# Layer-1 attention: products with the values ahead of the next scores on TensorE

## The diff under test

In each turn of the loop TensorE's products with the values of the step before now stand ahead of the next step's scores. Everything else, the waits and the buffers too, is as it was.

```diff
         qk(0)
         for s in range(512 + 1):
             hp = s // 64
+            if s >= 1:
+                av(s - 1)
             if s + 1 < 512:
                 qk(s + 1)
-            if s >= 1:
-                av(s - 1)
             if s < 512 and hp + 1 < NP:
```

## The program it belongs to

```python
q = heads(x @ Wq + bq)
k = heads(x @ Wk + bk)
v = heads(x @ Wv + bv)
scores = jnp.einsum('bhid,bhjd->bhij', q, k) / jnp.sqrt(jnp.float32(dk))
...
bias = rel_emb[:, rel_idx]
attn = jax.nn.softmax(scores + bias[None], axis=-1)
out = jnp.einsum('bhij,bhjd->bhid', attn, v)
```

## The kernel as it stood

| what | value |
|---|---|
| median of 3 runs (lowest, highest) | 2774.31 us (2762.27, 3067.01) |
| the profiled execution's own time | 2755.23 us |
| its span (slowest of 8 cores, 2732.2 to 2753.7) | 2753.7 us |
| PE busy | 2182.3 us, 79% of the span |
| VectorE (DVE) busy | 1159.5 us, 42% |
| ScalarE (ACT) busy | 893.2 us, 32% |
| the stretch 836 to 1566 us: PE, DVE, ACT busy | 600.25, 487.20, 519.26 us of 730.00 |
| the same stretch: granted TensorE clock | 0.93 of full speed |

### Its profile

The page is one execution under the profiler, slowest core; times in us unless marked ns, Lnnn a source line. Parts: engine busy times, 40 slices in busy tenths (PEclk is TensorE's granted clock), DMA queues, the critical chain, the costliest instruction groups (busy, mean ns, idle before and its releaser), DMA issues.

```text
span 2753.7 us, 31735 instructions; the slowest of 8 cores (2732.2 to 2753.7 us)
## 1 busy us (share of the span) xinstructions
PE 2182.3 (79%) x10626; PEld 937.3 (34%) x10626; DVE 1159.5 (42%) x2045; ACT 893.2 (32%) x1141; POOL 198.6 (7%) x181
## 2 busy tenths in 40 slices
PE   1699656565696888888888699999679769869889
PEld 0244333333441222222222144444334324324334
DVE  4570443444337666666666512213223213213223
ACT  1135333333334777777777511010110110100110
POOL 0000211111006000000000100000000000000000
PEclk9999887778797999999999899999889989989999
DMA  7125110113034201110000163110232132242233
GB/s 171 33 41 83 40 39 32 35 36 69 31 68 139 46 1 38 38 38 16 23 31 1 22 94 54 24 31 1 44 49 31 31 62 31 31 61 31 31 54 123
DMA packets 99355, 127.37 MB, mean 46 GB/s; under 512 B 21888, under 2 KB 71680, under 8 KB 99072
## 3 DMA queue, kind: packets, MB, share of 16 engines
q0 software_dynamic: 82192, 63.19, 15.9%
q1 hardware_dynamic: 17008, 62.16, 6.5%
HBM read 171.47 MB, written 17.05 MB: 68 GB/s over the span
## 4 chain that ended last, share of the span: by engine, by line
PE 65%; ACT 13%; issue 8%; DVE 8%; DMA 6%; POOL 1%; DVEq 0%; ACTq 0%; SPq 0%; POOLq 0%
PE ps L705 25%; PE ps L717 12%; ACT arena L866 10%; PE ps L632 5%; PE ps L425 4%; DMA arena<-up_w 4%; PE ps L534 3%; PE ps L525 3%; PE ps L621 3%; PE ps L402 2%; PE ps L607 2%; PE ps L655 2%; PE ps L551 2%; DVE arena L1178 2%; DVE arena L1147 1%
## 5 line engine op out<-in xcount | busy, mean ns | idle before, releaser
L705 PE MATMUL ps<-arena 128*128 128x512 bf16 x3072 | 692.1, 389 | 158.1 <-DMA arena<-up_w 144.0
L866 ACT ACTIVATE arena<-ps 128x1024 bf16<-128x1024 f32 x512 | 518.0, 1024 | 209.8 <-PE ps L621 196.0
L705 PEld LDWEIGHTS ps<-arena 128*128 128x128 bf16 x3072 | 306.1, 100 | 542.9 <-issue 198.6
L1178 DVE TENSOR_TENSOR arena<-arena 128x1024 bf16<-128x1024 bf16 x512 | 375.5, 740 | 235.9 <-ACT arena L866 234.9
L783 ACT ACTIVATE arena<-ps 128x512 bf16<-128x512 f32 x192 | 114.7, 597 | 991.0 <-PE ps L705 991.0
L632 PE MATMUL ps<-arena 128*65 128x512 bf16 x1024 | 331.0, 406 | 109.3 <-DVE arena L1147 58.9
L717 PE MATMUL ps<-arena 128*128 128x512 bf16 x1536 | 332.5, 379 | 0.0
L1202 DVE TENSOR_TENSOR arena<-arena,ps 128x512 bf16<-128x512 bf16 x128 | 88.0, 688 | 458.3 <-PE ps L705 458.3
L621 PE MATMUL ps<-arena 64*128 64x512 bf16 x1024 | 209.5, 406 | 11.4 <-DVE arena L1139 8.4
L1215 DVE TENSOR_TENSOR arena<-arena,ps 128x512 f32<-128x512 f32 x192 | 132.0, 688 | 197.4 <-PE ps L717 197.4
L717 PEld LDWEIGHTS ps<-arena 128*128 128x128 bf16 x1536 | 150.3, 98 | 181.2
(11 more groups left out here) (138 smaller groups left out, 1586.9 us busy)
## 6 DMA issues: line engine op xcount, KB each, us to landing
arena<-x SPq DMA_DIRECT2D x32, 512.0 KB, 4.0
arena<-erel_d SPq DMA_DIRECT2D x16, 992.0 KB, 8.9
x_d<-arena SPq DMA_DIRECT2D x16, 512.0 KB, 2.6
arena<-x_d SPq DMA_DIRECT2D x16, 512.0 KB, 13.9
arena<-cmb_d POOLq DMA_DIRECT2D x16, 512.0 KB, 5.1
arena<-gate_w POOLq DMA_DIRECT2D x16, 512.0 KB, 7.7
arena<-up_w POOLq DMA_DIRECT2D x16, 512.0 KB, 9.5
arena<-down_w POOLq DMA_DIRECT2D x16, 512.0 KB, 11.1
```

Of the source, the lines that this page charges most:

```text
L705: m = e.matmul(bank(2 * (i % 3) + which), w[:, ci, (k % 2) * 128:(k % 2 + 1) * 128], xnT[:, ci, tb * 512:(tb + 1) * 512], start=(ci == 0), ...
L866: e.activation(attn[s % 4], ps[:, (s % 2) * 1024:(s % 2) * 1024 + 1024], AF.Exp).then_inc(a_ex, 1)
L1178: e.tensor_tensor(av_, av_, est[hp % 2][:, :, f0:f0 + 512], ALU.mult).then_inc(d_bm, 1)
```

## Expected

The prediction took a two-step chain through ScalarE, VectorE and TensorE to bound the loop: 768 us plus 131 us at the blocks, about 899 instead of 727, 172 us more, giving 2945 us, range 2865 to 3040.

## Timing with the edit

Change in run time: +8.0%.

With the change the kernel takes 2986.83 us (median of 3 runs, 2983.5 to 2987.01), against 2774.31 us. The ratio is 1.0798, with a 95% interval of 1.0746 to 1.085: slower. Ratios and their intervals here compare the fast runs alone and medians take in all, so a ratio isn't the quotient of the two medians beside it.

The account below looks back on a forecast made before the run.

Parts of the forecast that it names:

- The ring: Loop: exponential, VectorE's product, value products, scores, next exponential; 3.0 us for two steps, 1.5 a step, 768 us in all.
- undisturbed step: Loop step away from places such as block starts; taken as 1.08 us before the change, ScalarE and TensorE nearly full.
- One step less of scores is ready to cover the disturbances: Loop: disturbances such as block starts stay, with less cover; 32 blocks times 4.1 us, 131 us.
- the stalls of the 32 blocks: Block starts about 2.4 us each, slow matmuls, output scaling and evacuations some 1.7 us; 131 us in all.
- The disturbances vanish in a longer loop: Rival: slack on every engine absorbs 0.34 us a step; nearer 1.4 us a step, about 2780 us; within 2%: 0.05.
- The granted clock: Loop's new gaps: a lower clock would lengthen the chain beyond the sum; unpriced, so the range reaches further up.

## Looking back

### Why the prediction was right, and which term was too small

**The main cause.** The kernel lost 212.5 us because the next scores were put behind products with the values that wait for VectorE. That closed a ring over two steps: exponential 1.02 us, VectorE's product 0.69, two value products and the scores on TensorE 0.52 and 0.39, with the hand-overs 3.04 us, so 1.52 us a step instead of 1.09. Over 512 steps these 0.43 us are 220 us; the loop grew by 216 us on the slowest cores (726.7 to 943.0) and by 226 by the mean of the eight, so all else in it came out nearly even. With the values of two steps back ahead of the scores, the same order on TensorE but no wait for a product only just begun, the kernel took 2754.72 us, 0.9933 of the kernel before beside it (0.9885 to 0.998). So the wait costs, not the order.

**The ring, forecast at 3.0 us for two steps, measured 3.04.** It was put together from durations of the old trace, where no such ring existed: every piece was there, but the products with the values of step s-1 stood behind the scores of step s+1, so only the exponential lay between scores of the same banks. One reading was off by a little: the prediction took an undisturbed step of before as 1.08 us, five exponentials' 5.38 us divided by five; from start to start it is 1.09. The ring's composition was tested by shrinking one piece. With VectorE's product cut to half of its columns the product fell by 0.27 us, and two undisturbed steps of the changed kernel by 0.27 (3.04 to 2.77); the kernel took 2913.24 us, 73.6 less. In the old order the same cut left two undisturbed steps at 2.18 us, though that kernel gained 47 us (2761.54 to 2714.51) at the places where VectorE is late. The product of half the columns didn't take half the time: 0.425 against 0.692 us. An estimate from these two sizes is that some 0.16 us don't depend on the size (2 x 0.425 - 0.692). The Trainium skill, "VectorE: DVE Perf Modes", section on the TRN2 errata, gives for a bf16 copy a measured fixed term of about 150 cycles at 0.96 GHz, which is 0.156 us; the estimate from these traces agrees.

**"One step less of scores is ready to cover the disturbances": right in kind, too small in size.** The prediction gave the stalls of the 32 blocks 131 us beside the ring's 768, 899 us for the loop; the loop measured 943.0. Of the 44 us missed, 10 are the ring (778 instead of 768), and 34 are this term: 165 us instead of 131. Both misses lie on the same side, so the time inside the stated range owes nothing to errors that cancel. Blocks in the middle of the loop lose 28.9 - 16 x 1.52 = 4.6 us each, against 4.1 forecast; the first head pair takes 129.8 us where a later one takes 115.7, and the sum left out that its own share of stalls (110.4 against 88.8 before the change) stays; the last head pair, with no queries and keys to compute, takes 118.9, much of it at the lower clock. The block start was one piece of it: ScalarE idles 3.87 us there instead of 2.67. With the change undone in the 32 turns of the block starts alone the kernel took 2943.11 us, so these turns carry 44 us, a fifth of the loss, and four fifths stay without them.

**"The disturbances vanish in a longer loop": the strongest way to the other side did not happen.** The loop outside undisturbed steps cost 169 us before and 165 after, nearly the same. The idle time that the ring leaves every engine isn't used to catch up: after the stall that ends at 1330.08 us every second exponential starts at 1333.94, 1336.98 and 1340.01, at the pace of the ring.

**The granted clock was not the main cause, but it is in the sum.** In undisturbed steps it can't be the cause: those of 3.04 us for two ran at a granted 1.00, and with half of VectorE's product the loop ran at 0.86, below the changed kernel's 0.88, and was still faster. But in the loop as a whole the clock fell from 0.93 to 0.88 of full speed, and where it is low the kernel is slower. At a block start it fell to 0.50, the lower of the two levels (1.2 against 2.4 GHz), while TensorE stood idle for 2.99 us, and the pair of value products behind that took 1.03 us instead of 0.59. In the last head pair two steps of the ring took 3.69 us at 0.50 and 3.03 at 1.00. The prediction had named this as what could lengthen the chain beyond its sum, without a price. The Trainium skill, "TensorE: Matmul & The Clock Gate", Part 1, says that "the default state is throttled, and activity releases the throttle"; the fall in the idle time at the block start and the slow pair behind it agree with that.

**Not settled.** How much of the stalls' 165 us belongs to the lower clock is open; no run here holds the clock and changes the rest. Some 6 us of the eight cores' mean growth lie outside the loop, in unchanged code, and no run assigns them.

### What to carry to other kernels

In an in-order stream, what matters is not which of two independent products comes first but what the first one waits for: an instruction that has nothing left to wait for loses its lead as soon as one with a late wait stands ahead of it. Before reordering a software pipeline, write down the ring that runs through every engine and count how many steps it spans; here one step more of distance between exponential and value products (two steps back instead of one) made the same order as fast as the old one, slightly faster even. Add up the pieces from the trace of before: here they gave the new period within 2% (3.0 us forecast for two steps, 3.04 measured).

### What the runs showed of the hardware that was not expected

ScalarE was less full than the prediction said. Its exponential is shown with 1.02 us, but two of them in a row take less than twice that, as this row of ScalarE's timeline before the change shows:

```profile
1214.44 1.94 ACT L866 ACTIVATE arena<-ps 128x1024 bf16<-128x1024 f32 x2 [1.06 <-PE ps L621]
```

1.94 us for two is a distance of 0.92, so ScalarE could have gone on after 0.92 us where the undisturbed step took 1.09; there each exponential waited for TensorE's scores. The Trainium skill, "ScalarE: Activation LUTs", section "What ACT_TABLE_LOAD costs", says that back-to-back ACTIVATEs overlap by about 93 ns; the row agrees with 0.10 us.

The order of TensorE's three kinds of matmul in a step made no difference: scores, values, fill took 1.09 us a step, and values, scores, fill 1.08 with the values of two steps back, though the neighbours of the 64-row scores and of the 65-column products changed.
